# Router logits of both token halves in one product over 128 rows, with a block-diagonal router

### What is the reference?

```python
E, K, D, H, DOUT = 8, 2, 64, 128, 64
xn = (x - mu) * jax.lax.rsqrt(var + EPS) * gamma + beta
logits = jnp.einsum('bsd,de->bse', xn, Wr) + br
top_vals, top_idx = jax.lax.top_k(logits, K)
w = jax.nn.softmax(top_vals, axis=-1)
w_full = jnp.einsum('bsk,bske->bse', w, jax.nn.one_hot(top_idx, E, dtype=w.dtype))
for e in range(E):
    h = jax.nn.gelu(jnp.einsum('bsd,dh->bsh', xn, W1[e]) + b1[e], approximate=False)
    y = y + (jnp.einsum('bsh,hd->bsd', h, W2[e]) + b2[e]) * w_full[..., e, None]
```

### What was edited?

The router's weights become a 128 by 16 matrix: the 64 by 8 weights stand in the upper left and in the lower right block, and GpSimd fills the other two blocks with zeros. One product for each of four column pairs then gives the logits of column x and of column x + 4 side by side. `logits(n, 0)` and `logits(n, 1)` become one `logits(n)` at the place of the second (for group 0, at the place of the first), and `gate_scored` counts one for a group. The addition of the bias reads the logits in the new order and writes them in the old one.

```diff
-            wr, ew1, ew2 = psb("wr", [128, E]), psb("ew1", [128, E, HID]), psb("ew2", [HID, E, C])
+            wr, ew1, ew2 = psb("wr", [128, 2 * E]), psb("ew1", [128, E, HID]), psb("ew2", [HID, E, C])
...
-            expert_loads = ((wr[0:C], d["wr"][0:C]), (wr[C:], d["wr"][0:C]), (ew1[0:C], d["ew1"][0:C]),
+            expert_loads = ((wr[0:C, 0:E], d["wr"][0:C]), (wr[C:, E:], d["wr"][0:C]), (ew1[0:C], d["ew1"][0:C]),
...
                     e.wait_ge(on["cleared"].sem, on["cleared"].at(1))
+                    e.memset(wr[0:C, E:], 0.0).then_inc(on["cleared"].sem, 1)
+                    e.wait_ge(on["cleared"].sem, on["cleared"].at(2))
+                    e.memset(wr[C:, 0:E], 0.0).then_inc(on["cleared"].sem, 1)
+                    e.wait_ge(on["cleared"].sem, on["cleared"].at(3))
...
-                        e.wait_ge(on["gate_scored"].sem, on["gate_scored"].at(2 * n + 2))
-                        e.tensor_tensor(lg[:], bank[0][0:TP, HALF:HALF + GW * E].rearrange("t (w e) -> t w e", e=E),
-                                        br[:].unsqueeze(1).broadcast_to([TP, GW, E]), ALU.add).then_inc(on["gate_step"].sem, 1)
+                        e.wait_ge(on["gate_scored"].sem, on["gate_scored"].at(n + 1))
+                        e.tensor_tensor(lg[:].rearrange("t (x w) e -> t x w e", x=2),
+                                        bank[0][0:TP, HALF:HALF + GW * E].rearrange("t (w x e) -> t x w e", x=2, e=E),
+                                        br[:].unsqueeze(1).unsqueeze(1).broadcast_to([TP, 2, 4, E]), ALU.add).then_inc(on["gate_step"].sem, 1)
...
-                    def logits(n, half):
+                    def logits(n):
                         e.wait_ge(on["evacuated"].sem, on["evacuated"].at(2 * n + 2))
-                        e.wait_ge(on["gate_scored"].sem, on["gate_scored"].at(2 * n + half))
-                        at = slice(C * half, C * half + C)
                         for x in range(4):
-                            y = HALF + E * (4 * half + x)
-                            last = e.matmul(bank[0][0:TP, y:y + E], xn[at, n % 2, x], wr[at], start=True, stop=True)
+                            y = HALF + 2 * E * x
+                            last = e.matmul(bank[0][0:TP, y:y + 2 * E], xn[:, n % 2, x], wr[:], start=True, stop=True)
                         last.then_inc(on["gate_scored"].sem, 1)
...
-                    logits(0, 0)
+                    e.wait_ge(on["cleared"].sem, on["cleared"].at(3))
+                    logits(0)
                     hidden(0, 0)
-                    logits(0, 1)
...
-                            if x == 7 and n + 1 < G:
-                                logits(n + 1, 0)
                             m, k = output_at(n, x)
                             if m >= 0:
                                 outputs(m, k)
                             if x in (2, 5) and n + 1 < G:
                                 transposes(n + 1, x // 5)
                             if x == 7 and n + 1 < G:
-                                logits(n + 1, 1)
+                                logits(n + 1)
```

More of the change, by code:

```diff
@@ L110 @@
     "attn_output_added": "VectorE: a group's outputs are in the residual stream",
-    "gate_scored": "TensorE: half of a group's router logits",
+    "gate_scored": "TensorE: a group's router logits",
     "gate_step": "VectorE: a step of the gating",
```

### What did one profiled run look like?

The page is one execution under the profiler, slowest core; times in us unless marked ns, Lnnn a source line. Parts: engine busy times, 40 slices in busy tenths (PEclk is TensorE's granted clock), DMA queues, the critical chain, the costliest instruction groups (busy, mean ns, idle before and its releaser), DMA issues. The chain is left out here.

```text
span 2516.3 us, 43939 instructions
## 1 busy us (share of the span) xinstructions
PE 2066.5 (82%) x15732; PEld 969.0 (39%) x15732; DVE 1721.0 (68%) x3431; ACT 1391.7 (55%) x2295; POOL 1312.3 (52%) x678
## 2 busy tenths in 40 slices
PE   3259999895599988775888888888888887799997
PEld 0035555443355544333333333233333332444443
DVE  4559999775699996666666555666565654587774
ACT  1146666564467664565554555555455555456564
POOL 4746666424566655224554444555534555266655
PEclk9999999897699997896998999899899989799999
DMA  1000000000000000002000000000000000000000
GB/s 25 4 0 1 0 0 0 3 1 5 1 1 0 0 0 1 4 13 51 1 1 0 1 1 1 1 1 1 1 1 1 1 1 1 14 8 12 12 8 16
DMA packets 8630, 12.07 MB, mean 5 GB/s; under 512 B 4072, under 2 KB 6173, under 8 KB 8253
## 3 DMA queue, kind: packets, MB, share of 16 engines
q1 hardware_dynamic: 8508, 10.48, 1.6%
HBM read 4.05 MB, written 3.21 MB: 3 GB/s over the span
## 5 line engine op out<-in xcount | busy, mean ns | idle before, releaser
L1314 POOL TENSOR_TENSOR store<-store,spread 128x896 f32<-128x896 f32 x224 | 458.7, 2082 | 481.3 <-DVE spread L1432 471.4
L547 POOL TENSOR_TENSOR kbd<-ksb,heads 64x3136 f32<-64x3136 f32 x70 | 387.6, 5537 | 221.9 <-ACT ksb L634 221.9
L1403 DVE TENSOR_TENSOR running<-bank,running 128x448 f32<-128x448 f32 x392 | 230.9, 621 | 205.5 <-PE bank L1169 188.1
L246 POOL TENSOR_TENSOR stat<-stat,neghalf 112x8 f32<-112x8 f32 x98 | 164.3, 1676 | 253.8 <-DVE stat L227 249.7
L1327 ACT COPY store<-bank 128x448 f32<-128x448 f32 x224 | 119.2, 532 | 302.6 <-PE bank L1169 293.6
L1169 PE MATMUL bank<-qp,kno 64*128 64x448 f32 x896 | 212.5, 588 | 46.1 <-ACT store L1329 31.1
L1169 PE MATMUL bank<-qp,kno_late 64*128 64x448 f32 x896 | 214.4, 593 | 43.7 <-ACT store L1329 28.0
L584 PE MATMUL bank<-kbd,qwin 113*64 113x392 f32 x1072 | 225.0, 525 | 1.5 <-DVE P L699 1.0
L1232 PE MATMUL bank<-store,vst 128*64 128x448 f32 x896 | 202.1, 560 | 17.0 <-ACT store L1333 17.0
L693 DVE TENSOR_REDUCE mx<-bank 128x8 f32<-128x392 f32 x268 | 150.0, 560 | 82.8 <-PE bank L584 82.4
L1333 ACT ACTIVATE store<-store 128x896 f32<-128x896 f32 x224 | 204.6, 957 | 2.1 <-POOL store L1314 2.1
(11 more groups left out here) (187 smaller groups left out, 3855.5 us busy)
## 6 DMA issues: line engine op xcount, KB each, us to landing
out<-xr SPq DMA_DIRECT2D x28, 112.0 KB
kno<-kno SPq DMA_DIRECT2D x2, 784.0 KB, 7.3
kno_late<-kno_late SPq DMA_DIRECT2D x2, 784.0 KB, 7.2
px<-in_x SPq DMA_DIRECT2D x4, 196.0 KB
ew<-in_ew SPq DMA_DIRECT2D x3, 256.0 KB, 3.7
biasT<-in_ext SPq DMA_DIRECT2D x1, 704.0 KB
qwin<-in_ident SPq DMA_DIRECT2D x32, 9.4 KB
w<-in_w SPq DMA_DIRECT2D x6, 64.0 KB, 2.1
```

Of the source, the lines that this page charges most:

```text
L246: e.tensor_tensor(stat[:, 1, :], stat[:, 2, :], neghalf[:], ALU.pow).then_inc(on["rstd_ready"].sem, 1)
L547: e.tensor_tensor(kbd[0:C, k], ksb[:, :, 0:WN].unsqueeze(2).broadcast_to([C, NW, NH, WN]), heads[:].unsqueeze(1).unsqueeze(3).broadcast_to ...
L1314: e.tensor_tensor(kept(U, k), kept(U, k), spread[:].unsqueeze(1).broadcast_to([128, 2, HALF]), ALU.add).then_inc(on["stored_shifted"].sem, 1)
L1403: last = e.tensor_tensor(running[:, half], M[:, half, 0:HALF], running[:, half], ALU.max)
```

### How long did it take before?

| | |
|---|---|
| median of 3 runs | 2514.32 us (2513.51 to 2514.39) |
| the profiled execution's own time | 2518.19 us |
| its span | 2516.3 us |
| granted TensorE clock, mean | 0.928 |
| TensorE matmuls busy | 2066.5 us, 82% of the span |
| VectorE busy | 1721.0 us, 68% |
| ScalarE busy | 1391.7 us, 55% |
| GpSimd busy | 1312.3 us, 52% |

### What was predicted before the run?

TensorE was taken to set the pace in the mixture of experts. Groups 0, 11 and 12 (2.1 to 2.6 us) and the first lot (1.0 us) gave about 3.3 us, so 2511.0 us, range 2506.0 to 2514.2.

### What happened to the run time?

The kernel now needs 0.71% more time.

The changed kernel takes 2532.8 us (median of 4 runs, 2532.02 to 2534.41) against 2514.36 us (4 runs, 2513.51 to 2518.69). The ratio is 1.0071, with a 95% interval of 1.0053 to 1.0088: it is slower by 18.4 us. The profiled execution took 2534.41 us, its span is 2532.5 us, and the mean granted clock is 0.920.

The account below looks back on a forecast made before the run.

Parts of the forecast that it names:

- ten groups gain nothing from the dropped lot itself: Groups 1 to 10: column 7's transposes need column 5's product, issued behind output_add, so dropping the lot gains nothing there.
- TensorE merely waits 1.2 us instead of 0.5: After the second lot in groups 1 to 10: VectorE's series doesn't move, so only TensorE's wait grows.
- the way to slower: Stage's start: less TensorE work delays the clock's rise, about 8 us lost, about 2519 us; slower by over 0.2% 0.06.
- what is left over: Groups 0, 11 and 12 gain 0.69 to 0.88 us each, the stage's first lot 1.0 us; sum about 3.3 us.
- the wider product costs nothing: Router logits: eight passes with 16 columns and 128 rows instead of 8 and 64 should cost almost nothing.

### Why was the prediction wrong?

**The main cause.** The change makes the kernel 18.4 us slower because TensorE's clock falls after a wait that the change lengthens. In ten of the fourteen groups the transposes of column 7 need VectorE's product for column 5, which stands behind the three steps of output_add, VectorE's preparation of a later group. Dropping a lot of logits brings TensorE there 0.7 us sooner, so it waits 1.18 us instead of 0.50 us. After nine of these ten waits the granted clock goes from 1.00 to 0.50 (2.4 to 1.2 GHz), eight times for 6.8 us, and a group with such a fall lasts 27.3 us instead of 24.16 us. Three runs show it. With both lots kept, and only one more VectorE step ahead of that product, the wait was 1.1 us, the clock fell behind all ten waits, and the kernel took 2552.6 us against 2515.5 us. With the changed kernel's lot made a second time the wait was 0.29 us, the clock held in seven of the groups 1 to 9, and it took 2515.5 us. With output_add spread so that nothing waits, the changed kernel took 2493.9 us at full clock from group 0's end to the last group.

**Right: ten groups gain nothing from the dropped lot itself.** The prediction said that the wait for column 5 takes the place of the lot in ten groups and grows to 1.2 us. The trace has 1.18 us ten times, and a group whose clock doesn't fall lasts 24.16 us, exactly as before.

**Wrong: "TensorE merely waits 1.2 us instead of 0.5".** This is the step that failed. The wait was taken as idle time that costs nothing beyond itself, and the falls were not in the sum at all; a slow-down by more than 0.2% had a chance of 0.06. In groups 1 to 9 the falls cost 22.1 us in the profiled execution, against 4.75 us for the one fall in the trace of before, and two more follow behind. The hint was in the numbers before the change: the clock by stretches was 1.00 from 2180 to 2360 us, yet 0.91 from 2360 to 2420 us, in the middle of a stage with unchanging work:

```profile
2360.00:2420.00 60.00, 57.97 (x308) 27.64 (x308) 43.54 (x131) 36.06 (x52) 35.89 (x25) 0.91 0.04 12
```

`project`, the sixteen passes that open a group, took 3.25 us there once, where it took 1.79 us in the other groups. A clock that slips once behind ten waits of 0.50 us was a warning, and the change more than doubled that wait.

The Trainium skill, "TensorE: Matmul & The Clock Gate", section "HAM oscillation — how this bites in real kernels", describes a kernel whose clock drops anew in every tile because of a wait between bursts of matmuls. The pattern is like the one measured here, where the clock fell behind nine of ten waits. The gaps that the section warns of are longer than the 1.1 to 1.2 us behind which the clock fell in these runs, so by its rule it would have held; the measurement decides.

**Wrong: the way to slower.** The prediction saw the clock as the danger, but at the stage's start, by a delayed rise. There the changed kernel lost nothing: the rise came sooner, not later. From 2160 to 2180 us the granted clock was 0.75 where it was 0.62 before; the stretch from the second to the fourth `project` was 0.65 us shorter, and group 0 was 2.30 us shorter.

**About right: what is left over.** Groups 0, 11 and 12 and the first lot at the stage's start were to give 3.3 us. In group 12, where no clock fell, the distance of one group's logits to the next went from 21.48 to 20.69 us, 0.79 us of the 0.69 to 0.88 us foreseen. Group 0 and the start gave 2.95 us, where 1.7 to 1.9 us was foreseen; the clock's sooner rise, which the prediction didn't have, goes with the excess. In group 11 the fall covered it: that distance grew from 22.01 to 23.65 us.

**Right: the wider product costs nothing.** Eight passes over 128 rows and 16 columns take 0.89 us, over 64 rows and 8 columns 0.88 us.

**Open.** The runs show that lengthening the wait brings the falls and that taking it away ends them. Whether the wait does it alone, or only together with the short passes around it (logits, transposes and `project`), wasn't separated. Nor is the length of the wait the whole account: a fall came behind one of ten waits of 0.29 us, one of ten of 0.50 us, nine of ten of 1.18 us and ten of ten of 1.10 us. A wait of 0.53 us ahead of group 1's logits had a fall behind it with the lot made twice, and none in the kernel before. The moment at which a wait comes may matter too: once they had begun, the falls of the changed kernel followed one another at 27.3 us, just the length of a group with a fall, so each met the next group at the same place. No run moved the waits without changing their length.

### What carries over to other kernels?

Work taken from TensorE in front of a wait for another engine doesn't shorten the group, it lengthens the wait. And a longer wait isn't free: it can cost the clock of the busy stretch behind it, here 3.15 us a group for 0.7 us more of waiting. Mend the wait first, then drop the work: the same dropped lot, which cost 18.4 us, gained 11.9 us once VectorE's product was moved ahead of two of the three steps, for which nobody waited. Before a change, look whether the granted clock slips anywhere inside a stage of even work: here that slip, 0.91 over 60 us, was a sign ahead of the change of what a longer wait would cost.

### What did the runs show of the hardware?

Behind 19 of 20 waits of 1.1 to 1.2 us, with TensorE busy for nearly all of the rest, the granted clock halved, mostly for 6.8 us; the pieces of work at half clock took 1.69 to 3.18 us instead of 0.90 to 1.72 us. The fall did not come in the wait but behind it: at the end of one group of the changed kernel the clock was still 1.00 when work began again, and fell about 1.5 us later, when TensorE was already busy; with VectorE delayed it was about 1.0 us later. So the changed kernel with eight passes more in thirteen of the groups, which do nothing useful, was the faster one: 2515.5 us against 2532.8 us.

Between profiled executions the stages ahead of the changed one, whose code is the same in all of them, differed by up to 4.9 us (the stage's second `project` began between 2139.71 and 2144.59 us). From there to the end it was 372.3 us before, 389.9 us changed, 372.7 us with the lot made twice, 408.6 us with VectorE delayed, 350.1 and 362.5 us with output_add spread in the changed kernel and in the one before; these differences agree with those of the medians to within 0.9 us.
